# Cross-attention on one core: another order in the first stage, and a last stretch with scores in pairs of banks

### What is the reference?

```python
# x: (8, 512, 256)   ctx: (8, 1601, 256)   16 heads of 16, float32
q_ = (q @ Wq + bq).reshape(b, lq, 16, 16)
k_ = (k @ Wk + bk).reshape(b, lv, 16, 16)
v_ = (v @ Wv + bv).reshape(b, lv, 16, 16)
scores = jnp.einsum('bqhd,bkhd->bhqk', q_, k_) / np.sqrt(16)
attn = jax.nn.softmax(scores, axis=-1)
out = jnp.einsum('bhqk,bkhd->bqhd', attn, v_).reshape(b, lq, 256) @ Wo + bo
x = q + out
mu = jnp.mean(x, axis=-1, keepdims=True)
var = jnp.mean(jnp.square(x - mu), axis=-1, keepdims=True)
return (x - mu) / jnp.sqrt(var + 1e-05) * ln_g + ln_b
```

### What does the change do?

It has two parts. In the first stage the loads have another order: x, Wq, Wk, then the first context, all from SP, while the columns of the biases come in one contiguous load, laid out on the host. The value projections come before the second half of the keys. That second half goes through the shared tile `whole` instead of a place inside `probs`; so its eviction waits for the store of the first half, the exps no longer wait for its store, and the first eviction of the next batch's queries does. GpSimd does the ones, the residual and the split of the next x before it splits that half. The split of Wv stands before the "fk" pieces instead of behind them. From tile 400 (the 401st) to 415, the tiles that have no items, scores go into pairs of adjacent banks, three pairs in turn (banks 3 and 4, 5 and 6, 0 and 1, with the item ring taken over), and each exp covers 1024 columns.

```diff
@@ -114,7 +114,7 @@
 
         self.first = self.add([("pq", 0, m) for m in range(HALVES)] + [("fk", 0, j) for j in range(KPIECES)])
         later = ([("pk", 0, 0, j) for j in range(KPIECES)] + [("gk", 0, j) for j in range(KPIECES)]
-                 + [("pk", 0, 1, j) for j in range(KPIECES)] + [("pv", 0, j) for j in range(VPIECES)])
+                 + [("pv", 0, j) for j in range(VPIECES)] + [("pk", 0, 1, j) for j in range(KPIECES)])
         start = len(self.items)
         for n, it in enumerate(later):
             self.take_maxima(MAXIMA_SOON if n < SOON else MAXIMA_LATER)
@@ -125,6 +125,11 @@
         for s in range(TILES):
             for k, what in enumerate(GAPS[s % 2]):
                 self.gaps[s, k] = self.extras(s) if what == "extra" else self.take_maxima(what)
+
+        self.wide_from = max([s for s in range(0, TILES, 2) if any(len(self.gaps[s + n, k]) for n in range(2)
+                                                                   for k in range(len(GAPS[n])))]) + 2
+        self.last_items = [max(n for n in range(len(self.items)) if (self.items[n][0] in BY_ACT) == by_act)
+                           for by_act in (False, True)]
         self.ending = self.add([of_batch(it, BATCHES - 1) for _, it in ENDING])
         assert self.taken == len(maxima) and not self.owed
 
@@ -255,6 +260,7 @@
         psum = stack.enter_context(nc.psum_tensor("psum", [P, 8, BANK], F32))
         s_bank = [psum[:, n, :] for n in range(SBANKS)]
         ring = [psum[:, SBANKS + n, :] for n in range(RING)]
+        wide_banks = [psum[:, n:n + 2, :] for n in (SBANKS, SBANKS + 2, 0)]
         o_bank = psum[:, SBANKS + RING, :]
 
         weights_loaded = sem("weights_loaded")
@@ -397,10 +402,9 @@
             load_x(0)
             for n, w in enumerate((Wq, Wk)):
                 sp.dma_start(w_in[:, n], w.rearrange("(h p) n -> p h n", p=P)).then_inc(weights_loaded, 16)
-            with nc.allow_non_contiguous_dma("columns of biases"):
-                for t, v in ((bq_col, bq), (bk_col, bk), (bv_col, bv)):
-                    sp.dma_start(t[:, :], v.rearrange("(h p) -> p h", p=P)).then_inc(columns_loaded, 16)
-                sp.dma_start(bk_rows[:, :], bk_rows_in).then_inc(rows_bias_loaded, 16)
+            for n in range(2):
+                sp.dma_start(ctx_in[:, :, CTX_PARTS[n]], ctxT_in[0].rearrange("(h p) k -> p h k", p=P)[:, :, CTX_PARTS[n]]
+                             ).then_inc(first_ctx_loaded[n], 16)
             sp.dma_start(w_in[:, 2], Wv.rearrange("(h p) n -> p h n", p=P)).then_inc(wv_loaded, 16)
             sp.dma_start(wo[:, :, :], Wo.rearrange("(h p) n -> p h n", p=P)).then_inc(wo_loaded, 16)
 
@@ -545,8 +549,7 @@
                             "g p i r q -> (g p i) r q"), src[:, cols]).then_inc(q_written[m], 16)
 
             def store_k(b, m):
-                place = (k_high0, k_whole0) if b == 0 else (high_f32, whole[:, :])
-                for part, src in zip((HI, LO), place):
+                for part, src in ((HI, high_f32), (LO, whole[:, :])):
                     pool.dma_start(kparts[b, 2 * m:2 * m + 2, :, :, part * HD:(part + 1) * HD, :].rearrange(
                         "g p i r k -> (g p i) r k"), src).then_inc(k_written[m], 16)
 
@@ -592,17 +595,13 @@
                     pool.tensor_tensor(keys[0][rows, 1, cols], pair_whole[rows, cols],
                                        keys[0][rows, 1, cols].bitcast(F32), ALU.subtract).then_inc(pair_low, 1)
             pool.wait_ge(pair_low, 2 * KPIECES)
-            pool.wait_ge(act_took, took(plan.at["pk", 0, 1, KPIECES - 1]))
-            pool.tensor_tensor(k_high0.bitcast(F32R), k_whole0, zero[:, 0:1].to_broadcast([P, KP]), ALU.add
-                               ).then_inc(k_high[1], 1)
-            pool.wait_ge(k_high[1], 1)
-            pool.tensor_tensor(k_whole0.bitcast(F32R), k_whole0, k_high0, ALU.subtract).then_inc(k_split[1], 1)
-            pool.wait_ge(k_split[1], 1)
-            store_k(0, 1)
             pool.memset(keys[GROUPS - 1][:, :, :].bitcast(F32), 1.0).then_inc(keys_ones[GROUPS - 1], 1)
             pool.wait_ge(bias_made, 1)
             residual(0)
             split_x(1)
+            pool.wait_ge(act_took, took(plan.at["pk", 0, 1, KPIECES - 1]))
+            split_projection(0, KP, k_high[1], k_split[1])
+            store_k(0, 1)
             split_ctx(1)
 
             for b in range(BATCHES - 1):
@@ -633,10 +632,7 @@
 
         @block.scalar
         def _(act):
-            for n in range(2):
-                cols = CTX_PARTS[n]
-                act.dma_start(ctx_in[:, :, cols], ctxT_in[0].rearrange("(h p) k -> p h k", p=P)[:, :, cols]
-                              ).then_inc(first_ctx_loaded[n], 16)
+            act.dma_start(columns[:, :], columns_in).then_inc(columns_loaded, 16)
             act.wait_ge(x_loaded, 16)
             act.activation(xT[HI][:, :, :], x_in[:, :, :], ACT.Copy).then_inc(first_hi, 1)
             act.wait_ge(weights_loaded, 16 * 2)
@@ -650,8 +646,7 @@
                 cols = CTX_PARTS[n]
                 act.wait_ge(first_ctx_loaded[n], 16)
                 act.activation(ctxT[HI][:, :, cols], ctx_in[:, :, cols], ACT.Copy).then_inc(first_hi, 1)
-            act.wait_ge(columns_loaded, 16 * 3)
-            act.wait_ge(rows_bias_loaded, 16)
+            act.wait_ge(columns_loaded, 16)
 
             def take_first(n):
 
@@ -692,15 +687,12 @@
                 if it[0] == "pq":
                     m = it[2]
 
-                    if m == 0 and b == 1:
-                        act.wait_ge(first_k_written, 16 * KQ_STORES)
-                    elif m == 0 and b:
+                    if m == 0 and b:
                         act.wait_ge(k_written[1], 16 * KQ_STORES * b)
                     act.activation(whole[:, m * QUERIES:(m + 1) * QUERIES], bank, ACT.Identity,
                                    bias=bq_col[:, m:m + 1]).then_inc(act_took, 1)
                 elif it[0] == "pk":
                     _, b, m, j = it
-                    dst = whole if b else k_whole0
                     if j == 0 and b and m == 0:
 
                         for i in range(HALVES):
@@ -708,9 +700,8 @@
                     elif j == 0 and b:
                         act.wait_ge(k_written[0], 16 * KQ_STORES * b)
                     elif j == 0:
-
-                        act.wait_ge(weights_lo, 2)
-                    act.activation(dst[:, KFIRST[j]:KFIRST[j] + KWIDE[j]], bank[:, 0:KWIDE[j]], ACT.Identity,
+                        act.wait_ge(first_k_written, 16 * KQ_STORES)
+                    act.activation(whole[:, KFIRST[j]:KFIRST[j] + KWIDE[j]], bank[:, 0:KWIDE[j]], ACT.Identity,
                                    bias=bk_col[:, m:m + 1]).then_inc(act_took, 1)
                 elif it[0] == "pv":
                     j = it[2]
@@ -733,9 +724,10 @@
                                    bank, ACT.Copy).then_inc(act_took, 1)
 
             for n in plan.first:
+                if plan.items[n] == ("fk", 0, 0):
+                    act.wait_ge(wv_loaded, 16)
+                    act.activation(wparts[HI][:, 2, :, :], w_in[:, 2], ACT.Copy).then_inc(weights_hi, 1)
                 take_first(n)
-            act.wait_ge(wv_loaded, 16)
-            act.activation(wparts[HI][:, 2, :, :], w_in[:, 2], ACT.Copy).then_inc(weights_hi, 1)
             for n in plan.ahead:
                 it = plan.items[n]
                 if it[0] == "gk" or it[:3] == ("pk", 0, 0):
@@ -743,7 +735,8 @@
                 elif it[0] in BY_ACT:
                     take(n)
 
-            act.wait_ge(k_written[1], 16 * KQ_STORES)
+            act.wait_ge(weights_lo, 2)
+            act.wait_ge(pair_low, 2 * KPIECES)
 
             def exps(s, h):
                 rows = P if s % KTILES < FULL else REST
@@ -754,6 +747,16 @@
                 act.activation(probs[0:rows, s % PBUFS, h * BANK:(h + 1) * BANK], s_bank[n % SBANKS][0:rows, :],
                                ACT.Exp, scale=SCALE).then_inc(probs_ready, 1)
 
+            def exps_of_pair(s, p):
+                rows = P if s % KTILES < FULL else REST
+                n = PAIRS * (s - plan.wide_from) + p
+                act.wait_ge(scores_ready, GROUP * s + 2 * p + 2)
+                if p == 0:
+                    act.wait_ge(pv_done, s - PBUFS + 1)
+                act.activation(probs[0:rows, s % PBUFS, 2 * p * BANK:2 * (p + 1) * BANK],
+                               wide_banks[n % len(wide_banks)][0:rows, :, :].rearrange("p a b -> p (a b)"),
+                               ACT.Exp, scale=SCALE).then_inc(probs_ready, 2)
+
             def evacuate(s, k):
                 for n in plan.gaps[s, k]:
                     if plan.items[n][0] in BY_ACT:
@@ -770,7 +773,7 @@
                     act.wait_ge(item_made, plan.at["o", b - 1, QTILES - 1] + 1)
                 act.activation(o_out[:, g, :], o_bank, ACT.Copy).then_inc(o_copied, 1)
 
-            for s in range(0, TILES, 2):
+            for s in range(0, plan.wide_from, 2):
                 exps(s, 0)
```

(58 more changed lines are left out.)

### What does the profiler show before the change?

How to read it: one execution, slowest core, us unless ns; L and a number is a source line. 1 busy time by engine, 2 the same in 40 slices (tenths; PEclk the granted TensorE clock), 3 DMA queues, 4 the chain that set the end, 5 groups by cost and what they waited for, 6 DMA issues and landing times.

```text
span 1323.4 us, 22801 instructions
## 1 busy us (share of the span) xinstructions
PE 1274.1 (96%) x8596; PEld 604.1 (46%) x8596; DVE 1097.6 (83%) x1981; ACT 986.4 (75%) x1922; POOL 413.7 (31%) x345
## 2 busy tenths in 40 slices
PE   6979999999999999999999999999999999999996
PEld 5643454444544444444544445444444444443323
DVE  6759878998888988898789988899888987899903
ACT  4328778778777778778787778777787777887884
POOL 2635202633063420816036330634208160203000
PEclk8969999999999999999999999999999999999998
DMA  4675373923636264633738246372636226370000
GB/s 139 139 224 104 98 140 105 187 80 89 154 89 134 96 120 127 131 82 93 140 106 186 79 92 155 89 138 88 131 116 133 64 49 134 109 152 18 16 1 17
DMA packets 50151, 143.67 MB, mean 109 GB/s; under 512 B 14421, under 2 KB 16981, under 8 KB 50037
## 3 DMA queue, kind: packets, MB, share of 16 engines
q1 hardware_dynamic: 34664, 100.30, 34.2%
q0 software_dynamic: 14832, 40.27, 12.1%
q10 hardware_dynamic: 544, 1.64, 0.3%
HBM read 87.84 MB, written 53.35 MB: 107 GB/s over the span
## 4 chain that ended last, share of the span: by engine, by line
PE 83%; DVE 11%; ACT 3%; DMA 1%; issue 1%; SPq 0%; POOL 0%; DVEq 0%; POOLq 0%
PE psum L1056 27%; PE psum L1041 26%; PE psum L951 9%; DVE mx L839 8%; PE psum L1002 6%; PE psum L982 6%; PE psum L958 3%; ACT probs L754 2%; PE psum L972 2%; PE psum L1009 1%; DMA probs<-in_L_xattn_Wk 1%; PE psum L1022 1%; PE psum L1016 1%; DVE stats L883 1%; DVE y L893 1%
## 5 line engine op out<-in xcount | busy, mean ns | idle before, releaser
L839 DVE TENSOR_REDUCE mx<-psum 128x1 f32<-128x512 f32 x1536 | 973.1, 682 | 139.5 <-PE psum L951 138.6
L754 ACT ACTIVATE probs<-psum 128x512 f32<-128x512 f32 (+1 forms) x1664 | 876.0, 600 | 218.4 <-PE psum L1041 217.5
L1041 PE MATMUL psum<-qrys,keys 50*128 50x512 f32 (+1 forms) x1664 | 575.0, 441 | 15.5 <-ACT probs L754 9.3
L951 PE MATMUL psum<-keys,qrys 48*128 48x512 f32 x1536 | 538.3, 442 | 4.0 <-DVE mx L839 1.9
L1041 PEld LDWEIGHTS psum<-qrys,keys 50*128 50x128 f32 (+1 forms) x1664 | 264.3, 182 | 455.6 <-ACT probs L754 413.7
L1056 PE MATMUL psum<-probs,vals 128*17 128x512 f32 (+1 forms) x3328 | 439.8, 601 | 0.7 <-ACT probs L754 0.7
L951 PEld LDWEIGHTS psum<-keys,qrys 48*128 48x128 f32 x1536 | 244.0, 187 | 22.6 <-DVE mx L839 9.4
L533 POOL TENSOR_TENSOR high<-whole,zero 128x1604 fp32r<-128x1604 f32 (+1 forms) x21 | 53.2, 2535 | 478.6 <-ACT whole L713 458.2
L1056 PEld LDWEIGHTS psum<-probs,vals 128*17 128x17 f32 (+1 forms) x3328 | 55.3, 95 | 129.9 <-issue 115.4
L563 POOL TENSOR_TENSOR rstd<-mv,eps 128x1 f32<-128x1 f32 x32 | 6.0, 186 | 304.2 <-DVE mv L888 304.1
L1002 PE MATMUL psum<-wparts,ctxT 128*128 128x256 f32 (+1 forms) x624 | 88.0, 289 | 3.9 <-DVE negT L870 3.7
(11 more groups left out here) (87 smaller groups left out, 602.1 us busy)
## 6 DMA issues: line engine op xcount, KB each, us to landing
keys<-kparts SPq DMA_DIRECT2D x62, 401.0 KB, 9.0
vunits<-v_stage SPq DMA_DIRECT2D x8, 1768.0 KB, 6.1
vals<-vunits SPq DMA_DIRECT2D x32, 442.0 KB, 5.0
keys<-kparts SPq DMA_DIRECT2D x62, 200.5 KB, 7.5
ctx_in<-in_ctxT SPq DMA_DIRECT2D x7, 1604.0 KB, 6.7
kparts<-high POOLq DMA_DIRECT2D x14, 802.0 KB, 8.1
kparts<-whole POOLq DMA_DIRECT2D x14, 802.0 KB, 10.2
qrys<-qparts SPq DMA_DIRECT2D x62, 128.0 KB, 9.0
```

Of the source, the lines that this page charges most:

```text
L754: act.activation(probs[0:rows, s % PBUFS, h * BANK:(h + 1) * BANK], s_bank[n % SBANKS][0:rows, :], ACT.Exp, scale=SCALE).then_inc(probs_re ...
L839: dve.tensor_reduce(mx[u % 2][:, i, p, t, c:c + 1], bank, AX.X, ALU.max).then_inc(dve_took, 1)
L951: mm = pe.matmul(bank, qrys[g][rows, p, t * P:(t + 1) * P], keys[g][rows, p, c * BANK:(c + 1) * BANK], start=True, stop=True)
L1041: pe.matmul(s_bank[n % SBANKS][0:w, :], keys[g][rows, p, kt * P:kt * P + w], qrys[g][rows, p, :], start=True, stop=True).then_inc(scores_r ...
```

### How long did it take before?

| what | value |
| --- | --- |
| time, median of 3 runs | 1326.01 us (1323.87 to 1344.1) |
| the profiled execution: time, span | 1325.24 us, 1323.4 us |
| PE busy | 1274.1 us, 96% |
| DVE busy | 1097.6 us, 83% |
| ACT busy | 986.4 us, 75% |
| POOL busy | 413.7 us, 31% |
| ACT exp, 128x512 | 1664 x 600 ns |
| PE scores for the exps, for the maxima | 1664 x 441 ns, 1536 x 442 ns |
| busy from 80 to 100 us: PE, DVE, ACT | 14.23, 8.19, 6.02 us at a granted clock of 0.50 |
| busy from 1280 to 1290 us: PE, DVE, ACT | 9.49, 0.00, 8.81 us at a granted clock of 1.00 |

### Did it help?

About level: a run takes 0.38% less time than it did.

The changed kernel takes 1322.28 us (1315.92 to 1329.53, 20 runs) where the kernel before takes 1325.28 us (1321.92 to 1344.1, 20 runs). The ratio is 0.9962, with a 95% interval of 0.9947 to 0.9978: between 3 and 7 us faster.

The account below looks back on a forecast made before the run. TensorE, with VectorE close behind, was taken to set the pace through most of the span, with the change acting only on the two ends: 1326 − 3 (start) − 5 (end) = 1318 us, range 1312 to 1325.

Parts of the forecast that it names:

- 3 us from a new first stage: Start of the kernel: of about 12 us gained there, most is lost again, leaving about 3 us.
- 5 us from the last 16 tiles: End of the kernel: each of 16 tiles falls from 2.37 to 2.08 us or less, 4.6, say 5 us.
- 2.08 us or less: Last 16 tiles: time per tile, as an exp over 1024 columns hardly exceeds two narrow ones of 0.52 us.
- everything up to the last projection would move 5 us with the weights: Start: x, Wq and Wk land about 5 us sooner, and all work up to the last projection moves with them.
- about 72: Start: time in us of the last key piece, from which two GpSimd passes and a store follow.
- 6 + 10.2: Start, after the last key piece: two GpSimd passes of some 6 us, then a store of 10.2 us.
- about 89: Start: time in us when the key store ends and the next batch's first query eviction can follow; before, about 91.
- stated way to lose: Start: the key store lands near 99 us, the start then loses 8 us and the kernel takes 1329 us.
- the collision it named: Start: the key store collides with the next context's load and so lands near 99 us.

### Why was the prediction right, and which of its terms were not?

The prediction said 1318 us, 8 us less than before, in a range of 1312 to 1325: 3 us from a new first stage and 5 us from the last 16 tiles. The kernel takes 1322.28 us, 0.9962 of the time before, about 5 us less (3.0 by the medians). Range and direction hold, but that the sum fell into the range is in part luck: of the two terms one was too small and the other, in the traces, had the wrong sign, and the two errors offset each other.

**The main cause of the gain is the last 16 tiles.** From the last transposed shifts (the last piece of work that TensorE does between the tiles) to the last output copy (ScalarE's copy of the last unit) the kernel before takes 45.0 us and the changed one 36.8, or 38.0 where the clock is low in the first 8 us; a tile takes 1.83 us instead of 2.36. With this part alone, on the old first stage, the kernel takes 1314.6 us beside 1329.14, 0.9867 of the time before (0.9828 to 0.9906).

**Its size was off because its mechanism was only half seen.** The prediction took three exps that ran back to back in 1.56 us as ScalarE's full rate (0.52 us each), and so put a tile at "2.08 us or less" where it took 2.36. It takes 1.83. With six banks and exps of the old width it takes 1.93, so exps that find their banks full come every 0.48 us, and that, not the wider exp, is most of the gain: ScalarE had been idle for 2.38 of 20 us waiting for scores, and is not idle at all once the four banks of the finished items hold scores too and TensorE's work has the order that goes with them. (Banks and order were changed together.) The wider exp gives 0.10 of the 0.53 us for each tile; it saves two instructions in each, so about 0.05 us for one instruction between others.

For one ACTIVATE the Trainium skill (ScalarE: Activation LUTs, section Rules for kernel authors) budgets about 0.3 us, with a bias from memory, and 0.83 ns for each element. The trace agrees on the element ((1.83 / 2 - 1.93 / 4) / 512 is 0.84 ns). The 0.3 us cannot be held against the exps, which name no bias: one of 128x512 takes 0.60 us in the trace, where an eviction of the same size with a bias column takes 0.69. An exp more among others cost 0.05 us.

**The start was to gain 3 us and does not.** The step that failed is that everything up to the last projection would move 5 us with the weights. Wk did land 6 us sooner (its conversion starts at 6.91 us instead of 13.19), but the context, now queued behind it, landed at 14.6 and set the chain. The first maxima came 3.1 us earlier (26.60 against 29.69), but when the last piece of the first group's keys was evicted only 0.9 us of that were left (44.51 against 45.39; in the four other traces with this order it was 1.9 to 3.2 us), as TensorE's clock stayed low for longer. Busy time of PE, PEld, DVE, ACT and POOL, then the granted clock, from 30 to 40 us, first before, then after:

```profile
30.00:40.00 10.00, 9.63 (x33) 6.79 (x33) 5.96 (x10) 3.52 (x7) 3.21 (x4) 0.71 0.30 100
```

```profile
30.00:40.00 10.00, 10.00 (x28) 7.24 (x29) 4.80 (x8) 3.59 (x7) 3.77 (x4) 0.52 0.26 81
```

Six matmuls of a key piece took 2.30, 2.30 and 2.31 us in the changed kernel between 30 and 38 us, and 2.31, 2.04 and 1.28 between 31 and 38 us in the kernel before. The rest went in the last pieces: from 70 to 80 us the granted clock was 0.69, and the last key piece took 2.31 us again. It was evicted at 77.04 us, where the prediction had "about 72" and the last piece of the kernel before came at 76.38. This differs from one execution to the next: over the five traces with this order the last key piece came at 74.0 and 74.4 us where the clock from 70 to 80 us was 0.93 and 0.91, at 77.0 and 77.4 with 0.69 and 0.70, and at 78.5 with 0.50. What follows was sized well: the eviction of that piece, two passes on GpSimd that split it and the store took 18.4 us, where the prediction had 6 + 10.2, with two small terms forgotten (0.6 for the eviction, about 1 for issuing). The next batch's first query piece goes through the same tile and must wait for that store, so its eviction came at 95.47 us instead of "about 89", against 91.18 before, and ScalarE's first output copy (13 tiles into the stream) 4 us later than before. That is half of the prediction's stated way to lose (a store that lands near 99), although not for the collision it named: the next context's load was over about when the store began (issued at 77.1 us, 7.0 us to landing; the store is issued at 84.5).

**That the wait for this store is what the start pays was shown by taking it away.** With the second batch's queries in a place of their own, and the store of the keys left where it is, the kernel takes 1308.57 us beside 1329.14, 0.9823 of the time before (0.9784 to 0.9863); the eviction of the query piece comes at 86.10 us and the first output copy 12.4 us earlier. Of these, 9.4 are the wait; behind it TensorE works at a granted clock of 0.92 for 10 us instead of 0.55, and whether the wait is the reason for that is not shown. By this one trace the new first stage would have gained 6 to 8 us (first copy at 121.0, against 126.7 and 129.4 in two traces of the old one) if the queries did not go through the tile of the keys. Putting the second half of the keys back ahead of the values, with the shared tile kept, gave nothing (1322.25 us; 1318.1 for the changed kernel beside it): then the same tile makes ScalarE wait for the store of the first half.

**What stays open** is how much the first stage as changed costs. By the traces its first output copy is 4.5 us later on average (132.6 in four, 128.0 in two). The new first stage with the old last tiles measured 1.0003 of the time before (0.996 to 1.0045), which holds anything from 5 us gained to 6 lost. How the context's later landing and the low clock share the loss of the first 45 us was read from traces and not tried, and why the clock of one execution stays low for longer than that of another is not known.

### What carries over to other kernels?

When a stage runs out of one kind of work, give the buffers of that work to what remains: four idle PSUM banks, with an order of work that fills them, were worth 0.43 us in a tile of 2.36, and widening the instruction only 0.10. Before a transfer is moved out of the chain, look at which buffer the moved work now shares, and follow the first instruction that must wait for that buffer, above all on an engine that has the critical work queued behind that instruction. An exp rate read where the engine still waits for banks is not its full rate.

### What was not expected of the hardware?

The stretch from the first output copy to the last transposed shifts took 1130.4 to 1130.6 us in all eight traces, while the first output copy, with the same code ahead of it, differed by 2.7 us (two traces) and 4.8 us (four). The clock differed with it: from 60 to 80 us TensorE was granted 1.00 and 0.93 (for each 10 us) in the earliest of the four, and 0.66 and 0.50 in the latest. In the two, the 10 us behind the eviction of the first query piece had 1.00 and 0.53, and the stretch from there to the first output copy took 34.6 and 38.2 us. Over the 20 runs of the changed kernel the fastest, 1315.92 us, had a mean granted clock of 0.985, and the slowest, 1329.53 us, 0.972. A stretch at the lower level can cost as much as a wait: behind a wait of 9.4 us TensorE ran 8 us at a granted clock of 0.50, and the run that gave the next queries a place of their own, and so had no wait, was 12.4 us ahead, 3 of them from what came behind the wait. A low clock there is not bound to that wait, as the kernel before shows with its 0.53.
